# Cross-attention of a decoder layer: scores of all 16 heads of a query tile in one step, on four groups of 32 rows

### Which function is being tuned?

```python
q = _split(q_in @ Wq.T + bq)          # (2, 16, 1024, 16)
k = _split(k_in @ Wk.T + bk)          # (2, 16, 77, 16)
v = _split(v_in @ Wv.T + bv)
scores = jnp.einsum('bhqd,bhkd->bhqk', q, k) / 4.0
scores = scores - m_in * 1000000.0
attn = jax.nn.softmax(scores, axis=-1)
out = jnp.einsum('bhqk,bhkd->bhqd', attn, v)
out = out.transpose(0, 2, 1, 3).reshape(q_in.shape[0], -1, D_MODEL)
return out @ Wo.T + bo
```

### Which lines change?

A step of the loop is now a tile of 16 heads. Eight score matmuls replace four: each works on 32 rows (two heads) against a block-diagonal matrix of 2 x 77 columns, and the four row groups write into banks 0 to 3, the two halves of a tile side by side in each bank. The heads therefore lie in `sc` in another order, which `place_of` follows. The mask addition, the maximum and the subtraction each cover 16 x 77 = 1232 columns. `sc` keeps four slots, now of a whole tile, and LAG = 3 counts tiles. Only the first tile's scores are issued in the first projection, at its step NT + 8 (the two steps before were issued at NT + 7 and NT + 8). The key matrix is built with a mask of head pairs, made from `head_mask` by a sum. Left out of the diff are the declarations of that mask and its semaphore.

```diff
@@ -117,7 +118,8 @@
         q2t = carve(CT * B * T).rearrange("p (a t) -> p a t", a=CT)
         pt = carve(H * HALF).rearrange("p (h q) -> p h q", h=H)
         HB = P // DH
-        k2bd = carve(B * CT * HB * S2).rearrange("p (b a k) -> p b a k", b=B, a=CT)
+        NSC = 4
+        k2bd = carve(B * CT * 2 * S2).rearrange("p (b a k) -> p b a k", b=B, a=CT)
         v2 = carve(B * H * 32).rearrange("p (b h d) -> p b h d", b=B, h=H)
         ctx_sb = carve(B * C).rearrange("p (b c) -> p b c", b=B)
         ctx_t = carve(CT * B * S2).rearrange("p (a b k) -> p a b k", a=CT, b=B)
@@ -125,8 +127,8 @@
         bias2_row = carve(2 * C).rearrange("p (i c) -> p i c", i=2)
         mask_sb = carve(NT * S2).rearrange("p (t k) -> p t k", t=NT)
         FILLED = pos[0]
-        sc = carve(4 * HB * S2).rearrange("p (s h k) -> p s h k", s=4, h=HB)
-        mx2 = carve(4 * HB).rearrange("p (s h) -> p s h", s=4)
+        sc = carve(NSC * H * S2).rearrange("p (s h k) -> p s h k", s=NSC, h=H)
+        mx2 = carve(NSC * H).rearrange("p (s h) -> p s h", s=NSC)
         o2_sb = carve(2 * HALF).rearrange("p (g q) -> p g q", g=2)
         YT_AT = pos[0]
         yt = carve(2 * C).rearrange("p (s a q) -> p s a q", s=2, a=CT)
@@ -533,10 +535,10 @@
             for t in range(NT):
                 pool.wait_ge(xt_ready, t + 1)
                 nc.gpsimd.tensor_tensor(x_sb[:, t, :], x_sb[:, t, :], bias2_row[:, 1, :], ALU.add).then_inc(x_biased, 1)
-            for j in range(2 * NT):
-                pool.wait_ge(mx_done, j + 1)
-                nc.gpsimd.tensor_tensor(sc[:, j % 4], sc[:, j % 4],
-                                        mx2[:, j % 4, :].unsqueeze(2).broadcast_to([P, HB, S2]), ALU.subtract).then_inc(sub_done, 1)
+            for t in range(NT):
+                pool.wait_ge(mx_done, t + 1)
+                nc.gpsimd.tensor_tensor(sc[:, t % NSC], sc[:, t % NSC],
+                                        mx2[:, t % NSC, :].unsqueeze(2).broadcast_to([P, H, S2]), ALU.subtract).then_inc(sub_done, 1)
 
 
             pool.wait_ge(y2_done, 4 * NG)
@@ -878,11 +880,13 @@
             dve.wait_ge(c_evac, 1 + CT)
 
             dve.wait_ge(s_hm, 1)
+            nc.vector.reduce_sum(pair_mask[:], head_mask[:].rearrange("p (r i) -> p i r", i=2), AX).then_inc(s_pair, 1)
+            dve.wait_ge(s_pair, 1)
             for b in range(B):
                 for a in range(CT):
-                    nc.vector.tensor_tensor(k2bd[:, b, a].rearrange("p (h k) -> p h k", h=HB),
-                                            k2t[:, a, b].unsqueeze(1).broadcast_to([P, HB, S2]),
-                                            head_mask[:].unsqueeze(2).broadcast_to([P, HB, S2]), ALU.mult).then_inc(kv_done, 1)
+                    nc.vector.tensor_tensor(k2bd[:, b, a].rearrange("p (h k) -> p h k", h=2),
+                                            k2t[:, a, b].unsqueeze(1).broadcast_to([P, 2, S2]),
+                                            pair_mask[:].unsqueeze(2).broadcast_to([P, 2, S2]), ALU.mult).then_inc(kv_done, 1)
             for b in range(B):
                 dve.wait_ge(c_ready, 2 + CT + b)
                 nc.vector.tensor_tensor(v2[0:S2, b, :, 0:DH], psum[0:S2, 3 - b, 0:C].rearrange("p (h d) -> p h d", h=H),
@@ -932,18 +936,17 @@
 
             dve.wait_ge(mask_scaled, 1)
 
-            def cross_scores(j):
-                t = j // 2
-                dve.wait_ge(s2_ready, j + 1)
-                if j >= 4:
-                    dve.wait_ge(ptr_ready, 2 * (j - 3))
+            def cross_scores(t):
+                dve.wait_ge(s2_ready, t + 1)
+                if t >= NSC:
+                    dve.wait_ge(ptr_ready, 4 * (t - NSC + 1))
                 nc.vector.tensor_tensor(
-                    out=sc[:, j % 4].rearrange("p (b h) k -> p b h k", b=2),
-                    in0=psum[:, 2 * (j % 2):2 * (j % 2) + 2, 0:HB // 2 * S2].rearrange("p b (h k) -> p b h k", k=S2),
-                    in1=mask_sb[:, t, :].unsqueeze(1).unsqueeze(1).broadcast_to([P, 2, HB // 2, S2]),
+                    out=sc[:, t % NSC].rearrange("p (r h) k -> p r h k", r=4),
+                    in0=psum[:, 0:4, 0:4 * S2].rearrange("p r (h k) -> p r h k", k=S2),
+                    in1=mask_sb[:, t, :].unsqueeze(1).unsqueeze(1).broadcast_to([P, 4, 4, S2]),
                     op=ALU.add).then_inc(sc_done, 1)
-                dve.wait_ge(sc_done, j + 1)
-                nc.vector.reduce_max(mx2[:, j % 4, :], sc[:, j % 4], AX).then_inc(mx_done, 1)
+                dve.wait_ge(sc_done, t + 1)
+                nc.vector.reduce_max(mx2[:, t % NSC, :], sc[:, t % NSC], AX).then_inc(mx_done, 1)
 
             def cross_norm(c):
                 for g in range(NG):
@@ -957,11 +960,11 @@
                     nc.vector.tensor_tensor(y[:, half * QT:(half + 1) * QT, b * NG + g, :].rearrange("p t (h d) -> p t h d", h=G),
                                             o[:, :, :, 0:DH], rsum[:].unsqueeze(3).broadcast_to([P, QT, G, DH]), ALU.mult).then_inc(y2_done, 1)
 
-            for j in range(2 * NT + LAG):
-                if j < 2 * NT:
-                    cross_scores(j)
-                if j >= LAG and (j - LAG) % 8 == 7:
-                    cross_norm((j - LAG) // 8)
+            for t in range(NT + LAG):
+                if t < NT:
+                    cross_scores(t)
+                if t >= LAG and (t - LAG) % QT == QT - 1:
+                    cross_norm((t - LAG) // QT)
 
 
             number_of = e_rows[:, 0].unsqueeze(1)
@@ -1340,20 +1343,19 @@
             unit_pe(BLOCKS - 1, 1, maxima=False, rows=False, with_context=True)
             values(BLOCKS - 1, 1, TB - 1, False)
 
-            def cross_s(j):
-                t, a = j // 2, j % 2
-                if j == 0:
+            def cross_s(t):
+                if t == 0:
                     pe.wait_ge(added, NT)
                     pe.wait_ge(kv_done, B * CT + B)
-                if j % 8 == 0:
-                    pe.wait_ge(q2_evac, 2 * (j // 8) + 2)
-                if j >= 2:
-                    pe.wait_ge(sc_done, j - 1)
-                n_ = HB // 2 * S2
-                for s in range(2):
-                    half = slice(P // 2 * s, P // 2 * (s + 1))
-                    mm = pe.matmul(psum[:, 2 * (j % 2) + s, 0:n_], q2t[half, a, t * P:(t + 1) * P],
-                                   k2bd[half, t // TB, a, s * n_:(s + 1) * n_], start=True, stop=True)
+                if t % QT == 0:
+                    pe.wait_ge(q2_evac, 2 * (t // QT) + 2)
+                if t >= 1:
+                    pe.wait_ge(sc_done, t)
+                for a in range(CT):
+                    for r in range(4):
+                        rows = slice(32 * r, 32 * r + 32)
+                        mm = pe.matmul(psum[:, r, 2 * a * S2:2 * (a + 1) * S2], q2t[rows, a, t * P:(t + 1) * P],
+                                       k2bd[rows, t // TB, a, :], start=True, stop=True, tile_position=(32 * r, 0))
                 mm.then_inc(s2_ready, 1)
 
             def project(stage):
@@ -1364,7 +1366,7 @@
                     pe.wait_ge(exp_done, 32 * UNITS)
                 else:
                     pe.wait_ge(y2_done, 3 * NG)
-                    pe.wait_ge(sc_done, 2 * NT)
+                    pe.wait_ge(sc_done, NT)
                 for t in range(NT + 10):
                     if t < NT:
                         k = base + t
@@ -1400,8 +1402,8 @@
                         for a in range(CT):
                             mm = pe.transpose(psum[:, 4 + t % 2, a * P:(a + 1) * P], x_sb[:, t - 6, a * P:(a + 1) * P], ident[:])
                         mm.then_inc(xt_ready, 1)
-                    if stage == 0 and NT + 7 <= t < NT + 9:
-                        cross_s(t - NT - 7)
+                    if stage == 0 and t == NT + 8:
+                        cross_s(0)
                     if stage == 1:
                         router(t)
                     elif t >= 11 and t % 2 == 1:
@@ -1446,16 +1448,20 @@
 
             pe.wait_ge(v2_ones, 1)
 
+            def place_of(a, h):
+
+                return h // 2 * 4 + a * 2 + h % 2
+
             def cross_t(j):
                 c, a = j // 8, j % 2
-                pe.wait_ge(sub_done, j + 1)
+                pe.wait_ge(sub_done, j // 2 + 1)
                 for s in range(2):
                     if j >= 1:
                         pe.wait_ge(ptr_evac, 2 * j + s - 1)
                     if j % 8 == 0 and c >= 1:
                         pe.wait_ge(y2_done, 4 * c)
                     for h in range(4):
-                        mm = pe.transpose(psum[0:S2, 4 + s, h * P:(h + 1) * P], sc[:, j % 4, 4 * s + h, :], ident[:])
+                        mm = pe.transpose(psum[0:S2, 4 + s, h * P:(h + 1) * P], sc[:, j // 2 % NSC, place_of(a, 4 * s + h), :], ident[:])
                     mm.then_inc(ptr_ready, 1)
 
             def cross_pv(c):
@@ -1481,16 +1487,17 @@
                     mm = pe.transpose(psum[:, 4 + k % 2, t * P:(t + 1) * P], o2_sb[:, k % 2, t * P:(t + 1) * P], ident[:])
```

(22 more changed lines are left out.)

### Where does the old version spend its time?

One profiled execution on the slowest core, in us unless ns is written; L12 is line 12 of the kernel. 1 busy time (PEld: TensorE's weight loads), 2 busy tenths in 40 slices (PEclk: granted clock), 3 DMA queues, 4 the chain that ended last, 5 costly groups with the idle time before them and its releaser, 6 DMA issues.

```text
span 884.0 us, 15972 instructions
## 1 busy us (share of the span) xinstructions
PE 756.9 (86%) x4299; PEld 402.2 (45%) x4300; DVE 591.3 (67%) x1061; ACT 468.0 (53%) x926; POOL 211.1 (24%) x297
## 2 busy tenths in 40 slices
PE   3687699999999999999999999998870599999920
PEld 2462123333333323333323655555770599999920
DVE  6456988888888888888842547675675155555526
ACT  3422137777777777777788765445540122222226
POOL 8600043000000000000001136442157123333323
PEclk9998869999999999999999999999965599999975
DMA  6089660605060504200016000000714122222244
GB/s 202 19 188 223 214 97 25 97 24 78 22 96 25 96 25 75 46 25 25 25 48 215 1 1 1 1 1 1 240 67 150 49 71 71 71 71 71 66 145 159
DMA packets 72292, 69.13 MB, mean 78 GB/s; under 512 B 9702, under 2 KB 61664, under 8 KB 72128
## 3 DMA queue, kind: packets, MB, share of 16 engines
q1 hardware_dynamic: 68848, 59.34, 28.0%
q0 software_dynamic: 3408, 9.34, 2.9%
HBM read 45.49 MB, written 23.18 MB: 78 GB/s over the span
## 4 chain that ended last, share of the span: by engine, by line
PE 76%; DVE 10%; issue 4%; ACT 3%; DMA 3%; POOL 2%; SPq 1%; DVEq 0%; ACTq 0%; POOLq 0%
PE psum L1260 14%; PE psum L1249 13%; PE psum L1196 11%; PE psum L1521 8%; PE psum L1531 8%; PE psum L1458 3%; PE psum L1393 3%; PE psum L1355 2%; PE psum L1172 2%; DVE stat L811 2%; PE psum L1469 2%; POOL x_sorted L558 2%; PE psum L1184 2%; PE psum L1417 1%; DVE alpha L771 1%
## 5 line engine op out<-in xcount | busy, mean ns | idle before, releaser
L811 DVE TENSOR_REDUCE stat<-psum 128x1 f32<-128x1024 f32 x256 | 301.9, 1218 | 48.5 <-PE psum L1196 48.4
L633 ACT ACTIVATE xt<-psum 128x512 f32<-128x512 f32 x512 | 277.3, 602 | 107.2 <-PE psum L1249 96.7
L1196 PE MATMUL psum<-big 96*128 (+1 forms) x512 | 161.0, 398 | 14.5 <-DVE stat L811 10.1
L1249 PE MATMUL psum<-big 99*128 (+1 forms) x512 | 170.5, 384 | 0.3 <-ACT xt L633 0.3
L1260 PE MATMUL psum<-xt,v_ring 128*32 128x512 f32 x1024 | 136.4, 605 | 0.5 <-ACT xt L633 0.5
L1249 PEld LDWEIGHTS psum<-big 99*128 (+1 forms) x512 | 48.7, 97 | 147.3 <-ACT xt L633 54.3
L497 POOL TENSOR_TENSOR mparts<-stat,minus_one 128x16 bf16<-128x16 f32 x16 | 3.9, 244 | 380.5 <-DVE stat L811 380.5
L1196 PEld LDWEIGHTS psum<-big 96*128 (+1 forms) x512 | 47.3, 99 | 79.8 <-DVE stat L811 28.6
L1521 PEld LDWEIGHTS psum<-xt,v_ring 128*128 128x128 f32 x624 | 78.9, 199 | 3.7 <-issue 1.8
L1521 PE MATMUL psum<-xt,v_ring 128*128 128x128 f32 x624 | 79.6, 283 | 1.1 <-ACT xt L723 0.6
L723 ACT COPY xt<-psum 128x256 f32<-128x256 f32 x39 | 14.5, 373 | 122.5 <-PE psum L1509 122.5
(11 more groups left out here) (177 smaller groups left out, 891.6 us busy)
## 6 DMA issues: line engine op xcount, KB each, us to landing
big<-qk_parts SPq DMA_DIRECT2D x96, 128.0 KB, 5.7
v_ring<-v_heads SPq DMA_DIRECT2D x16, 512.0 KB, 3.9
big<-in_L_ffn_W SPq DMA_DIRECT2D x16, 512.0 KB, 8.4
xt<-x_sorted SPq DMA_DIRECT2D x39, 129.0 KB, 2.2
v_heads<-big SPq DMA_DIRECT2D x16, 256.0 KB, 8.5
qk_parts<-big SPq DMA_DIRECT2D x10, 384.0 KB, 3.7
big<-y_token SPq DMA_DIRECT2D x6, 512.0 KB, 8.2
qk_parts<-y SPq DMA_DIRECT2D x6, 384.0 KB, 2.5
```

The source lines that it names most:

```text
L633: nc.scalar.activation(probs[:, kt % 2 * G + h, :], psum[:, st_bank(i, q if last else None), :], ACT.Exp, scale=SCALE).then_inc(exp_done, 1)
L811: nc.vector.reduce_max(stat[:, q, i:i + 1], sm_tile(slot), AX).then_inc(sm_free, 1)
L1196: mm = pe.matmul(psum[:, 2 * slot + c, :], stack_ap(q_stack, n, slice(0, STACK), h, q * HALF + t * P, P), stack_ap(k_stack, n, slice(0, ST ...
L1249: pe.matmul(psum[:, st_bank(i, q if last else None), :], stack_ap(k_stack, n, slice(0, STACK + 3), h, kt * P, P), stack_ap(q_stack, n, sli ...
```

### What were the times without the change?

| | before |
|---|---|
| time, median of three runs | 880.02 us |
| profiled execution: its own time | 885.84 us |
| profiled execution: span | 884.0 us |
| TensorE busy | 756.9 us (86%) |
| VectorE busy | 591.3 us (67%) |
| ScalarE busy | 468.0 us (53%) |
| GpSimd busy | 211.1 us (24%) |
| cross-attention scores, first to last start | 527.8 to 607.3 us |

### What happened to the run time?

The kernel needs nearly the same time, 0.32% more.

The changed kernel took 882.70 us, the median of nine runs (881.57 to 884.47), against 880.02 us for the kernel before in nine runs beside it (877.85 to 881.89). The ratio is 1.0032, with a 95% interval of 1.0019 to 1.0045: slower by about a third of a per cent, where 876 us had been forecast.

What follows compares the result with a forecast made beforehand. The prediction took TensorE to set the pace in the query-tile loop: about 7.5 us saved over fifteen or so tiles, less 3.5 us of idle TensorE at the start, net about 4 us, giving 876 us, range 870 to 882.

Steps and rivals of the forecast that it cites:

- The scores on four row groups: Loop over query tiles: four groups of 32 rows overlap as the two did, scores falling from 1.44 to 0.9 us a tile.
- The feared case: Score matmuls: groups run one after another, 2.1 us a tile, kernel about 893 us; slower by over 0.2% given 0.17.
- A tile at 2.96 us: Loop over query tiles: TensorE needs 2.06 + 0.9 = 2.96 us a tile against 3.49.
- The saving that I counted: Loop over query tiles: fifteen or so tiles at 0.5 us are worth about 7.5 us.
- The start of the loop: Pipeline start: first transposes near 540, a delay of about 5.5 us, of which 3.5 us counted as idle TensorE.
- VectorE and GpSimd: Query-tile loop: VectorE falls from 3.2 to 2.9 us and just keeps up; GpSimd's subtraction, 2.44 us, stays under that.
- Everything outside this stage should keep its time: Rest of the kernel, outside the stage with the query-tile loop: no change in time.

### Why was the prediction wrong?

The forecast was 876 us, 4 us faster; the kernel went from 880.02 to 882.70 us (ratio 1.0032, interval 1.0019 to 1.0045). Two causes make this up. The gain didn't come, because the cross-attention stage won next to nothing: it took 87.6 us in three traces of the changed program, and before 87.1 us in a trace without a fall of the clock and 88.7 us in two with one. Its pipeline now starts 5.3 us later, and its loop gives back less than planned, because two groups of transposes now follow each other directly and the second waits 0.34 us for its PSUM bank. With the transposes going round four banks instead of two that wait was gone, and the stage took 79.5 us. And the kernel became slower rather than equal mainly because the expert loop, whose source wasn't touched, takes 1.5 us more: with 47 waiting instructions put into VectorE's program ahead of that loop it took its old time, and the kernel couldn't be told from the one before (0.9999, interval 0.9977 to 1.0022).

- **The scores on four row groups: right, and better than forecast.** The estimate was 0.9 us a tile, from the overlap that two groups of 64 rows showed; sixteen instructions took 0.74 us against 1.44 us before. The feared case, groups that run one after another, didn't occur. The Trainium skill, page "TensorEngine Tiling (Array Packing)", section "Key Properties", says that different tiles of the array can load weights and multiply in parallel; by that rule, the trace agrees, with sixteen score instructions whose recorded lengths, 0.29 us each, add up to 4.7 us, far over the 0.81 us in which they all ran.
- **A tile at 2.96 us: this step failed.** It summed the work of TensorE (2.06 us of transposes and 0.9 us of scores) and put the waits between them at nothing. The tile took 3.17 us. The transposes of a half tile fill two PSUM banks, and each bank must be cleared by an exponential of 0.54 us before it is filled again. Before, the scores of the next half (0.72 us) stood between two halves and covered that. Putting all scores of a tile in one place left two halves side by side, and a wait of 0.34 us between them: 1.41 to 1.44 us for a half where 1.03 us were counted. In the last round of four tiles, which has no scores left, it comes seven times in a row, where it came three times before. With the transposes going round four banks a tile took 2.63 us, the stage 79.5 us, and the kernel 875.29 us, 0.6% less than the kernel before (0.9941, interval 0.9923 to 0.9958).
- **The saving that I counted: too large.** The forecast took 0.5 us on fifteen tiles, 7.5 us; in the steady loop a tile gained 0.32 us (3.49 to 3.17). The three later rounds of four tiles, 6.0 us by that count, won 1.68, 1.31 and 1.36 us, 4.4 us in all (against the trace of the kernel before in which the clock stayed up). In the last round the changed kernel has no scores left to do, where the kernel before still did four half tiles (4 x 0.72 us), but four more of its half tiles meet the new wait at 0.38 us each (1.41 us in place of 1.03 us), and that leaves 1.36 us.
- **The start of the loop: delay right, price too low.** The forecast had the first transposes 5.5 us later; it was 5.3 us (8.49 against 3.15 us after the last query matmuls). It charged 3.5 us of idle TensorE, and the two waits for VectorE's addition came to 3.81 us (1.80 and 2.01). What it put at nothing is the clock: in all three traces of the changed kernel (one of them with VectorE's padding) the granted clock fell to half speed (1.2 GHz) just after the second wait, 0.69 on the mean from 535 to 540 us in the first. The next scores and transposes took 4.35 to 4.41 us where a tile of the steady loop, bank wait included, takes 3.17 us: 1.2 us for the clock. When the first value matmuls began 4.8 us were missing, the new bank waits of the first tiles among them. With a lag of two tiles instead of three the first transposes came 2.8 to 3.0 us earlier, the clock stayed at 1.00 in its one trace, the stage took 84.2 us, and the kernel took 877.99 us (0.9977, interval 0.9951 to 1.0003).
- **VectorE and GpSimd: right.** Addition and maximum took 1.44 us each and the subtraction 2.25 us; neither held up the steady loop.
- **"Everything outside this stage should keep its time": this step failed.** The change made VectorE's program 47 instructions shorter ahead of the expert loop (the traces have 2493 executed instructions in place of 2540). In the changed kernel one instruction of VectorE's sequencer in that loop then came 96 ns late in 16 of 17 turns (130 ns after a register load, in place of 34 ns), and the loop from its fourth step on took 140.03 us in place of 138.5 us: 16 x 0.096 us is 1.5 us. With 47 instructions of waiting put back ahead of the loop it took 138.51 us, the late instruction was gone, and the kernel took 880.87 us (0.9999, interval 0.9977 to 1.0022). So the 47 missing instructions cost the 1.5 us, by the place of the loop in VectorE's program or by the length of that program, which the padding restored together. The Trainium skill, page "Runtime: NRT & Kernel Launch", section "Instruction fetch mechanics", says that an engine's instruction memory is refilled in blocks of 256 instructions and that a taken branch out of its window stalls. This case doesn't bear out such a refill here: the traces of the changed kernel show one packet of instructions in the whole loop of 17 turns, and why this one place is 96 ns slower stays open. That the delay reaches TensorE through the load of the next tile, which waits for VectorE's note of the tile before, is argued from the order of waits and wasn't tried alone.

The terms together: 1.5 us in the expert loop, 0.45 us by which an execution's time exceeds its profiled span by more than before, and, in the stage, 0.5 us against the undisturbed trace of before or -1.1 us against the disturbed ones make 0.9 to 2.4 us. The measured 2.7 us, with an interval of 1.7 to 4.0 us, lies at the upper end of that, and what is left over isn't explained. The 0.45 us was there in every run of the changed kernel and its variants (2.19 to 2.31 us above the span, against 1.73 to 1.87 us). It doesn't come from TensorE's longer program: the kernel before with 256 more instructions on TensorE stayed at 1.75 to 1.80 us. Nor does it come from VectorE's shorter one: with the 47 instructions put back it was 2.19 to 2.28 us. What it comes from is open.

### What carries over to other kernels?

When small steps are merged into a larger one, look at what the old interleaving hid: the work between two users of the same pair of PSUM banks may be all that kept a wait away, so add up not only each engine's work but also the shortest time in which a buffer comes round again. A lag counted in steps doubles in time when the steps double; set it again, and price the start of the pipeline, a fall of the clock after its idle time included. A difference of a few tenths of a per cent can lie in a loop that nobody touched, so compare the traces outside the change too, and from more than one execution of each kernel.

### What did the runs show of the hardware that was not expected?

- Where a loop stands in VectorE's program, or how long that program is, can cost time: 96 ns in a turn, 1.5 us over the loop, gone when 47 waiting instructions were put ahead of it.
- Four row groups overlapped as fully as two: sixteen recorded instructions of 154 columns took 0.74 us and four of 308 columns 0.72 us, and each row group gets 616 columns in both cases (4 x 154, 2 x 308), so a whole tile now costs what half a tile did.
- Instructions that only wait for semaphores already set aren't free in number: 256 of them on TensorE, 0.11 us each, filled the 27.6 us ahead of the next matmul, where TensorE had idled for 18.8 us, so that matmul came 8.8 us late.
- Whether the clock falls between two value rounds of the kernel before differs from one execution to the next (two of three traces), and it moves the stage by 1.6 us. In the changed kernel it fell at the start of the loop in all three traces, for about 1.2 us of time.
